# Four first row tiles of x loaded at once instead of two by two

**Profile.** How to read it: one execution, slowest core, us unless ns; L and a number is a source line. 1 busy time by engine, 2 the same in 40 slices (tenths; PEclk the granted TensorE clock), 3 DMA queues, 4 the chain that set the end, 5 groups by cost and what they waited for, 6 DMA issues and landing times.

```text
span 2974.7 us, 49140 instructions; the slowest of 8 cores (2948.9 to 2974.7 us)
## 1 busy us (share of the span) xinstructions
PE 2753.0 (93%) x15152; PEld 1366.6 (46%) x15152; DVE 2035.2 (68%) x3786; ACT 1155.2 (39%) x2090; POOL 595.4 (20%) x710
## 2 busy tenths in 40 slices
PE   5999889988878888889999999999989999999999
PEld 3444445544444455443444444444434444444444
DVE  5635567677777777762777767767777777676776
ACT  4536678866666777752201202112012021020220
POOL 1001112111100011012342131220234412303113
PEclk9999999999999999999999999999999999999999
DMA  9353345533333222348974444445999644444467
GB/s 215 107 116 52 59 72 91 95 67 55 58 56 59 38 50 49 54 82 159 178 140 91 88 88 86 85 86 110 176 165 186 115 86 90 91 90 86 85 101 155
DMA packets 96587, 290.68 MB, mean 98 GB/s; under 512 B 13136, under 2 KB 24400, under 8 KB 93776
## 3 DMA queue, kind: packets, MB, share of 16 engines
q0 software_dynamic: 62688, 219.18, 42.4%
q1 hardware_dynamic: 32064, 68.17, 9.7%
q10 hardware_dynamic: 1584, 0.18, 0.0%
HBM read 467.85 MB, written 29.36 MB: 167 GB/s over the span
## 4 chain that ended last, share of the span: by engine, by line
PE 69%; DMA 9%; DVE 8%; ACT 7%; issue 6%; POOL 1%; DVEq 0%; SPq 0%; ACTq 0%; POOLq 0%
PE sc L1245 21%; PE ps L1245 21%; PE ps L1118 8%; DMA ex<-y1sp 5%; PE ps L1142 4%; PE sc L1079 4%; DVE statS L713 3%; DMA xnT<-w 3%; PE sc L1163 3%; PE ps L1201 2%; PE ps L1184 2%; PE sc L1170 2%; ACT ar L998 1%; PE sc L1104 1%; ACT xnT L998 1%
## 5 line engine op out<-in xcount | busy, mean ns | idle before, releaser
L1245 PE MATMUL sc<-ar,xnT 128*128 128x512 f16 (+1 forms) x2560 | 568.3, 381 | 9.7 <-DMA xnT<-w 3.1
L1245 PE MATMUL ps<-ar,xnT 128*128 128x512 f16 (+1 forms) x2560 | 563.3, 379 | 4.0 <-DVE tmp L797 3.3
L773 DVE TENSOR_TENSOR xnT<-xnT 128x1024 bf16<-128x1024 bf16 x640 | 467.8, 731 | 74.1 <-DMA xnT<-w 68.0
L713 DVE TENSOR_REDUCE statS<-sc 128x1 f32<-128x1024 f32 (+7 forms) x384 | 347.2, 911 | 240.9 <-PE sc L1170 185.4
L1245 PEld LDWEIGHTS sc<-ar,xnT 128*128 128x128 bf16 x2560 | 250.5, 98 | 317.3 <-issue 20.1
L1245 PEld LDWEIGHTS ps<-ar,xnT 128*128 128x128 bf16 x2560 | 250.3, 98 | 306.7 <-issue 5.3
L1163 PE MATMUL sc<-ar 128*128 128x512 bf16 (+3 forms) x640 | 213.7, 350 | 106.8 <-ACT xnT L998 73.0
L1338 POOL DMA_DIRECT2D xnT<-w x256 | 138.7, 545 | 583.6 <-PE sc L1245 303.6
L1142 PE MATMUL ps<-ar 128*128 128x512 bf16 x992 | 241.8, 384 | 13.6 <-DMA ar<-wo 9.7
L1118 PE MATMUL ps<-xnT,ar 128*128 128x512 f16 x1024 | 247.0, 391 | 7.7 <-ACT tmp L947 7.3
L998 ACT ACTIVATE ar<-sc,statS 128x768 bf16<-128x768 f32 (+7 forms) x256 | 207.5, 811 | 78.6 <-DVE statS L713 78.3
(11 more groups left out here) (127 smaller groups left out, 3648.8 us busy)
## 6 DMA issues: line engine op xcount, KB each, us to landing
xnT<-w POOLq DMA_DIRECT2D x256, 512.0 KB, 7.0
ar<-wq POOLq DMA_DIRECT2D x64, 512.0 KB, 6.6
ar<-wo POOLq DMA_DIRECT2D x64, 512.0 KB, 6.7
ar<-x SPq DMA_DIRECT2D x16, 1024.0 KB, 7.2
ar<-xT SPq DMA_DIRECT2D x48, 256.0 KB, 10.0
outT<-ar SPq DMA_DIRECT2D x48, 256.0 KB, 9.2
y1sp<-tmp POOLq DMA_DIRECT2D x64, 128.0 KB, 6.8
ex<-y1sp SPq DMA_DIRECT2D x64, 128.0 KB, 10.3
```

The lines of the kernel that those rows point to most:

```text
L713: e.tensor_reduce(stat(u, 2 * r + (a > 0)), scb[pc % 2][:, 0:b - a], axis=AX.X, op=ALU.max, negate=True).then_inc(s_max, 1)
L773: e.tensor_tensor(wsum(i), wblk(U, x), wblk(U, y), op).then_inc(s_ws, 1)
L1245: mm = e.matmul(corner(U, bank), left[:, k * 128:(k + 1) * 128], x, start=(k == 0 and not adds), stop=(k == 7), skip_group_check=adds)
```

**Timings so far.**

| | us |
|---|---|
| timed, median of 3 | 3248.91 |
| timed, lowest and highest | 2987.95, 3299.78 |
| profiled execution, its own time | 2976.34 |
| span of the profiled core | 2974.7 |
| spans of the eight cores | 2948.9 to 2974.7 |
| busy in the span: TensorE | 2753.0 (93%) |
| VectorE | 2035.2 (68%) |
| ScalarE | 1155.2 (39%) |
| GpSimd | 595.4 (20%) |

**Reference program.**

```python
xn = _layernorm(x, axis=-1)                     # (x - m) / sqrt(v + eps), rows of 2048
# attention
q, k, v = xn @ Wq.T, xn @ Wk.T, xn @ Wv.T
q, k = rope(rms_norm(q), rms_norm(k))
Rq, Rk = xn @ Wrq.T, xn @ Wrk.T                 # low-rank bias, 12 heads x 32
scores = q @ k^T / sqrt(D) + bias(Rq, Rk)       # causal
attn = softmax(scores) @ v @ Wo.T
# feed-forward, 2048 -> 8192 -> 2048
ffn = gelu(xn.astype(float16) @ W0.T + b0) @ W1.T + b1
return x + attn + ffn
```

**Modification.** Tiles 0 to 3 of x get a buffer and a semaphore each, and their loads wait for nothing. Tiles 0 and 1 stay where they were (in V's region, at XS_O); tiles 2 and 3 go to the region at P_O, the first part of which later holds the squares of K and the other work arrays of K. From tile 4 on the two buffers at XS_O alternate as before: tile 4 waits for tile 0 to be normalised (before: tile 2), tile 5 for tile 1 (before: tile 3), tile 6 on for tile t-2 as before. GpSimd's weight loads wait for the same tiles as before.

```diff
-    xst = ar[:, XS_O:XS_O + 2 * 4096].bitcast(F32)
-    s_feed = [sem("feed0_loaded"), sem("feed1_loaded")]
+    s_feed = [sem("feed%d_loaded" % i) for i in range(4)]
+    def x_row(t):
+
+        o = P_O + (t - 2) * 4096 if t in (2, 3) else XS_O + t % 2 * 4096
+        return ar[:, o:o + 4096].bitcast(F32)
+
+    def x_loaded(t):
+
+        return (s_feed[t], 16) if t < 4 else (s_feed[t % 2], 16 * (t // 2))
+
     def sync_program(e):
         for t in range(NT):
-            if t >= 2:
-                e.wait_ge(s_norm, t - 1)
-            e.dma_start(xst[:, t % 2 * 2048:(t % 2 + 1) * 2048],
-                        d_x[t * 128:(t + 1) * 128, :]).then_inc(s_feed[t % 2], 16)
+            if t >= 4:
+                e.wait_ge(s_norm, 1 if t == 4 else 2 if t == 5 else t - 1)
+            e.dma_start(x_row(t), d_x[t * 128:(t + 1) * 128, :]).then_inc(x_loaded(t)[0], 16)
...
         def normalise(t):
-            f, a = t, ln_at(t)
-            xs = xst[:, f % 2 * 2048:(f % 2 + 1) * 2048]
-            e.wait_ge(s_feed[f % 2], 16 * (f // 2 + 1))
+            a = ln_at(t)
+            xs = x_row(t)
+            e.wait_ge(*x_loaded(t))
...
         def x_here(t):
-            e.wait_ge(s_feed[t % 2], 16 * (t // 2 + 1))
+            e.wait_ge(*x_loaded(t))
```

More of the change, by code:

```diff
@@ L842, in normalise @@
                 e.wait_ge(s_sq, t)
-            e.activation(sqd, xst[:, f % 2 * 2048:(f % 2 + 1) * 2048], AF.Square,
+            e.activation(sqd, x_row(t), AF.Square,
                          accum_out=lnS[:, a + 1:a + 2]).then_inc(s_sq, 1)
```

**Outcome.** Run time went up by 1.0%.

The changed kernel took 3016.74 us (median of 20 runs, 2991.74 to 3391.56) against 2994.97 us for the kernel before in the same comparison (median of 20, 2965.42 to 3415.65). Without the runs in which a whole die was held at a lower clock, the ratio is 1.010, with a 95% interval of 1.007 to 1.013: slower by 21 to 39 us, where 3.5 us less had been forecast. The profiled execution took 3020.73 us, its slowest core 3019.2 us.

A forecast was written before the change was run, and what follows sets the result against it. Loads and VectorE were taken to set the pace of the start-up, with TensorE nearly always busy behind it. The lowest time before, 2987.95 us, less the 3.5 us of removed waiting gave 2984 us; range 2968 to 3300 us.

The forecast's parts named there:

- Tile 2 would be here before VectorE is free, so its 3.53 us of waiting go: Start-up: with four buffers tile 2 lands before 20.8 us, so VectorE's idle 3.53 us after tiles 0 and 1 vanish.
- the forecast gain: About 3.5 us less of 2976 us, 0.1%, all from the start-up.
- The chain behind them moves up whole: Start-up: the work behind the removed wait, 5.87 us for a tile, moves earlier; first projection near 35.2 us, before 38.71.
- The sum: Whole kernel: the removed 3.53 us wait, with nothing added to any engine, gives about -3.5 us of 2976.
- The strongest way to the other side: Start-up DMA: four loads sharing engines land tile 0 3 to 7 us later, K's weights behind; about 2991 us, within 2%.
- Nothing is added to any engine: Whole kernel: the change gives no engine extra work, so no cost stands against the 3.5 us gain.
- Behind the start the shift is carried to the end: After the first projection: TensorE is nearly always busy; its one wait, 1.35 us near 66 us, is for VectorE, not x.
- The range: Whole kernel: 2968 to 3300 us, reaching up for the chip's spread, with timed runs before up to 3299.78 us.
- The chance of 0.96 for a time within 2%: Whole kernel: 0.96 for within 2%, against 0.02 for faster and 0.02 for slower by over 2%.

**Why the prediction was wrong.**

The main cause of the measured outcome: the change keeps the queues of x and of the weights full, and ten small constant loads, whose packets take turns with the large ones, are in 36 us later (49.04 us against about 13.3 us); TensorE waits for all of them before its first transpose. That transpose moved from 15.17 to 49.29 us, and the first K product from 38.71 to 66.22 us. With the constants in one load of few packets and the change otherwise whole, the first K product started at 34.1 to 36.6 us and the ratio to the kernel before was 1.0002 (0.9967 to 1.0036) instead of 1.010 (1.007 to 1.013).

- **Tile 2 would be here before VectorE is free, so its 3.53 us of waiting go: held.** Tiles 2 and 3 were here at 17.05 and 23.83 us (forecast near 15 and 19). Behind the first transpose the chain became shorter: from there to the first K product 16.93 us, before 23.54 us. Not all of these 6.61 us are the forecast gain, as VectorE had normalised tile 1 while TensorE still waited for the constants. With the constants in one load, so that the first transpose was not held, the stretch took 19.97 us, 3.57 us less than before.
- **"The chain behind them moves up whole", first K product near 35.2 us: failed.** This is the step that broke. The chain of four tiles has a second input, the constants, which were in at about 13.3 us (7.8 + 5.5) and were needed at 15.17 us: less than 2 us of slack, hidden because VectorE's tile came last. The sum looked only at the wait that ended last and not at the one just behind it. The terms: +34.12 us for the first transpose, -6.61 us behind it, +27.51 us in all. With tiles 2 and 3 held until the constants were in, and nothing else taken back, the first K product was at 38.7 to 41.6 us and the ratio 1.0008 (0.9984 to 1.0032).
- **The strongest way to the other side was sought in the right place, and mis-sized.** The prediction asked what four loads in flight would do to tile 0 and K's weights: 3 to 7 us, about 2991 us. Tile 0 was not late (7.59 us, before 8.51). The loads that suffered were those with the most packets for their bytes, the small constants: 1584 packets for 0.18 MB, cst included. Before the change their last 1277 packets had gone through between 10 and 12 us, when the queue of x had run dry and the weights' had only begun; with four tiles of x in the queue there was no such gap. Between 15 and 30 us, x, weights and constants got 349, 347 and 348 packets while they moved 2.51, 1.02 and 0.02 MB.
- **"Nothing is added to any engine": right for the work, not for the order of the loads.** The early tiles 4 and 5, and the weights that GpSimd issues behind them, keep the queues full longer. In the changed kernel the constants took turns with the weights alone from 35 us on. With those two tiles waiting as before, the first transpose came near 39 us, the first K product at 54.8 to 56.9 us, and the ratio was 1.0048 (1.0027 to 1.0069).
- **Behind the start the shift is carried to the end: held, the wrong way round.** The projections end 24.9 us later than before, and no later stage had slack for it. With the constants in one load they ended 5.4 us earlier, and the mean span of the cores with a granted clock of 0.984 or more was 4.8 us shorter than before (two standard errors are 2 us): the forecast gain, once the constants were out of the way.
- **The range**, 2968 to 3300 us, held the median of 3016.74 us only because it was drawn wide for the spread of the chip. The direction was wrong: 3.5 us less was forecast and 21 to 39 us more measured. The chance of 0.96 for a time within 2% was borne out, though not by the reasoning behind it.

Not the cause of the shift: TensorE's clock. In the profile after, cores 0 and 1 show a mean granted clock of 0.976 and 0.975 and spans some 30 us above the others; but the six other cores, at 0.986 to 0.990, have spans 28.9 us above the median before as well. In four of the changed kernel's timed runs no core was below 0.985, and these took 2991.74 to 2995.51 us, some 25 us above the six lowest runs of the kernel before (2965.42 to 2971.36 us). After its long wait TensorE ran its first 48 matmuls for K in 12.18 us, before the change in 13.16 us (11.85 to 13.29 and 11.96 to 13.36 us over the eight cores): the idle start cost no clock beyond itself.

Also not the cause, as measured: the new place of tiles 2 and 3, which is in both of the runs that came back to the kernel before (tiles 2 and 3 held until the constants were in, ratio 1.0008; constants in one load, 1.0002), and the bytes moved ahead, all of which are in the second of them.

**What to carry to other kernels.**

Before a load is pulled ahead, list every load that is in flight beside it and every wait that sits just behind the one that ends last; a few us of slack there is all that the change may use up. Small loads with a row per partition paid here by the packet, those queued ahead of them included: join them into one load, let each consumer wait only for what it uses, or let the large loads start when the small ones are in. The Trainium skill, "DMA: Bandwidth & Descriptors", section "Rules for kernel authors", tells one to coalesce many small transfers into a large one; here joining ten loads changed nothing in the kernel before (ratio 1.0002) and took away a loss of 1% in the changed one.

**What the hardware showed that was not expected.**

A load of 32 KB, issued at 7.74 us as the last of eleven small ones on ScalarE's queue, took 41.30 us beside two busy queues and 5.5 us where the others ran dry for some 2 us, on every core alike (39.8 to 43.3 against 5.4 to 7.0 us). The turns are short: before the change, from 8 to 9 us, the queue of x and that of the constants got 43 packets each, over 16 engines, for 0.34 MB and under 0.01 MB. A busy share of the DMA engines near 1 does not tell the two cases apart: from 10 to 50 us it was 0.99 before and 1.01 after, at 211 and 210 GB/s.

Two neighbouring cores ran some 200 us within the first 400 us at a lower granted clock, in the profile of the changed kernel and in one that was as fast as the kernel before. Runs of the kernel before show it too, as one of 2999.28 us with cores 0 and 1 at a mean of 0.976. The windows view of core 1 of the changed kernel, 200 to 300 us, with 1.00 in the same window before:

```profile
200.00:300.00 100.00, 99.00 (x410) 42.84 (x409) 26.82 (x62) 35.07 (x69) 11.10 (x17) 0.81 0.54 100
```

There 16 matmuls of the projections took 4.37 us instead of 3.62 us. What sets it off is left open. In the changed kernel's runs the cores concerned ended 16 to 33 us behind the mean of the others, which makes a single comparison of slowest cores coarse.
